# A gated attention and feed-forward block: GpSimd's subtraction for the third pair of row blocks, moved from the last attention slot into the first feed-forward unit

## What was changed

`y_lower(2)` of GpSimd's program is called behind `last_sum(0)`, the sum of the first feed-forward unit, and no longer in the slot of block 63. No other engine's program is changed, and what is computed is the same.

```diff
-                if last and e in (2, 4, 6):
+                if last and e in (2, 4):
                     y_lower(e // 2 - 1)
...
             last_sum(0)
+            y_lower(2)
             for U in range(NU):
```

## The program it belongs to

```python
def reference(x, ctx_1024, g_xattn, g_ffn, w_q, w_k, w_v, W1, b1, W2, b2):
    # attention: q = LN(x) w_q, k = ctx w_k, v = ctx w_v, causal softmax
    x = x + jnp.tanh(g_xattn[0]) * _L0_xattn_ref(_layernorm(x), ctx_1024, ctx_1024, w_q, w_k, w_v, 1)
    # feed-forward: gelu(LN(x) ternary(W1)^T + b1) ternary(W2)^T + b2
    x = x + jnp.tanh(g_ffn[0]) * _L0_ffn_ref(_layernorm(x), W1, b1, W2, b2)
    return x
```

## The kernel as it stood

| what | before |
|---|---|
| median of 3 runs | 1601.86 us |
| the profiled execution's own time | 1601.66 us |
| its span in the profile | 1599.9 us |
| TensorE matmul busy (PE) | 1571.4 us, 98% |
| VectorE busy (DVE) | 1093.0 us, 68% |
| ScalarE busy (ACT) | 811.7 us, 51% |
| GpSimd busy (POOL) | 477.7 us, 30% |
| mean granted TensorE clock | 0.995 |
| share of PE in the chain that ended last | 95% |

### Its profile

One profiled execution on the slowest core, in us unless ns is written; L12 is line 12 of the kernel. 1 busy time (PEld: TensorE's weight loads), 2 busy tenths in 40 slices (PEclk: granted clock), 3 DMA queues, 4 the chain that ended last, 5 costly groups with the idle time before them and its releaser, 6 DMA issues.

```text
span 1599.9 us, 26070 instructions
## 1 busy us (share of the span) xinstructions
PE 1571.4 (98%) x10028; PEld 980.5 (61%) x10028; DVE 1093.0 (68%) x1824; ACT 811.7 (51%) x1448; POOL 477.7 (30%) x468
## 2 busy tenths in 40 slices
PE   7799999999999999999999999999999999999998
PEld 4455556565656656565666666666666666666665
DVE  6665657668777878766567676766776677667654
ACT  2333434433333333333666666666666666666664
POOL 3211111111111111134143453444444453345320
PEclk9999999999999999999999999999999999999999
DMA  7437667554655655653322242223233333223110
GB/s 211 112 95 185 158 172 162 140 159 120 168 135 166 146 153 133 141 134 73 83 78 77 47 100 76 76 47 99 77 77 68 78 87 84 80 48 99 51 50 27
DMA packets 307532, 170.81 MB, mean 107 GB/s; under 512 B 268160, under 2 KB 268176, under 8 KB 306128
## 3 DMA queue, kind: packets, MB, share of 16 engines
q1 hardware_dynamic: 306512, 166.78, 42.2%
q10 hardware_dynamic: 720, 2.10, 0.4%
q0 software_dynamic: 176, 0.27, 0.1%
HBM read 70.53 MB, written 33.55 MB: 65 GB/s over the span
## 4 chain that ended last, share of the span: by engine, by line
PE 95%; DVE 1%; issue 1%; ACT 0%; DVEq 0%
PE s_ps L1243 14%; PE e_ps L1243 14%; PE s_ps L1308 12%; PE o_ps L1338 11%; PE t_ps L1270 10%; PE v_ps L1289 10%; PE t_ps L1187 7%; PE o_ps L1187 7%; PE v_ps L1187 7%; PE m_ps L1187 3%; PE e_ps L1338 0%; DVE wv_s L994 0%; DVE ctx_s L749 0%; ACT ctx_s L557 0%; DVE negmax L904 0%
## 5 line engine op out<-in xcount | busy, mean ns | idle before, releaser
L1046 DVE SCALAR_TENSOR_TENSOR v_s<-xnT,sc,v_s 128x512 f16<-128x512 f32 x256 | 238.5, 952 | 106.5 <-ACT v_s L674 106.5
L667 ACT ACTIVATE xnT<-tT,b_s 128x256 f32<-128x256 f32 x384 | 173.9, 500 | 182.5 <-DVE tT L1040 66.4
L1243 PE MATMUL s_ps<-w_s,v_s 128*128 128x512 f16 x1024 | 262.9, 379 | 0.0
L1243 PE MATMUL e_ps<-w_s,v_s 128*128 128x512 f16 x1024 | 262.8, 379 | 0.0
L567 ACT ACTIVATE p<-s_ps,ebias,esc 128x128 f32<-128x128 f32 (+3 forms) x64 | 53.2, 831 | 344.6 <-DVE ebias L908 344.6
L1308 PE MATMUL s_ps<-ctx_s,tT 128*128 128x512 f16 (+3 forms) x1152 | 197.7, 326 | 2.4 <-DVE tT L865 2.3
L1338 PE MATMUL o_ps<-v_s,pT 128*128 128x512 f16 x840 | 191.6, 379 | 0.0
L1270 PE MATMUL t_ps<-xnT,a_s 128*128 128x256 f16 x1488 | 174.1, 274 | 6.8 <-issue 6.5
L1289 PE MATMUL v_ps<-wv_s,ctx_s 128*128 128x512 f16 x768 | 177.7, 381 | 2.9 <-DVE v_s L872 2.9
L674 ACT ACTIVATE v_s<-xnT,sc 128x512 f16<-128x512 f32 x256 | 176.3, 712 | 7.5
L1243 PEld LDWEIGHTS e_ps<-w_s,v_s 128*128 128x128 f16 x1024 | 100.1, 98 | 121.0
(11 more groups left out here) (176 smaller groups left out, 2409.0 us busy)
## 6 DMA issues: line engine op xcount, KB each, us to landing
out_y<-x_ring SPq DMA_DIRECT2D x128, 256.0 KB, 2.2
x_ring<-in_x SPq DMA_DIRECT2D x64, 256.0 KB, 2.9
raw<-in_ctxT SPq DMA_DIRECT2D x7, 2048.0 KB, 7.8
raw<-out_y SPq DMA_DIRECT2D x44, 256.0 KB, 3.6
w_in<-in_w1T SPq DMA_DIRECT2D x16, 512.0 KB, 3.8
w_in<-in_w2T SPq DMA_DIRECT2D x16, 512.0 KB, 4.0
x_ring<-out_y SPq DMA_DIRECT2D x20, 256.0 KB, 3.4
raw<-in_ctxT SPq DMA_DIRECT2D x2, 1024.0 KB, 16.6
```

The costliest lines, as they stand in the source:

```text
L667: a.activation(g32n[:, j, half * 2 * P:(half + 1) * 2 * P], src, ACT.Gelu, bias=b1_s[:, f:f + 1], scale=1.0 / YN).then_inc(g_act, 1)
L1046: v.scalar_tensor_tensor(out=g_s[:, U % 2, j, LO], in0=g32n[:, j], scalar=col(C_SG), in1=g_s[:, U % 2, j, HI], op0=ALU.mult, op1=ALU.subtr ...
L1243: last_mm = mm(y_ps[i], g_s[:, U % 2, j, a, i * P:(i + 1) * P], w2_s[:, f, :], start=(U % UG == 0 and n == 0 and a == HI), stop=(U % UG == ...
```

## Measured

About level: a run takes 0.33% less time than it did.

| what | before | after |
|---|---|---|
| median | 1602.0 us (6 runs, 1600.83 to 1602.36) | 1595.84 us (6 runs, 1595.32 to 1597.61) |
| ratio | 1 | 0.9967, 95% interval 0.9954 to 0.9979 |
| the profiled execution's own time | 1601.66 us | 1597.61 us |
| its span | 1599.9 us | 1595.8 us |
| VectorE busy | 1093.0 us | 1090.3 us |

The medians differ by 6.2 us; the ratio of 0.9967 is 5.3 us of 1602.0, and its interval 3.4 to 7.4 us. GpSimd does the same work as before.

A forecast was written before the change was run, and what follows sets the result against it. The prediction took TensorE, busy for 98% of the span, to bound the kernel. Savings of 3.3 us of wait and 2.9 us of clock made 6.2 us, giving 1595.8 us, 8 in 10 between 1594.3 and 1598.6.

The forecast's parts named there:

- VectorE stands while GpSimd works: Last attention slot: the weight sums take 4.62 against 1.28 us because VectorE stands during GpSimd's subtraction, 3.34 us.
- The rival that the DMA transposes in that stretch were to blame: Last attention slot: transposes of p_s slow the weight sums, so the 3.9 us wait stays; slower given 0.03.
- TensorE waits some 0.6 us: Before the last weight sum releases TensorE: its wait falls from 3.9 to some 0.6 us, saving 3.3 us.
- The clock falls in the wait: Behind TensorE's 3.9 us wait: half clock slows two products and the last context product, costing 2.9 us.
- The sum: Whole kernel: 3.3 us of wait and 2.9 us of clock save 6.2 us, giving 1595.8 us.
- the clock term: Two products and the last context product at full clock instead of half save 0.85 + 0.87 + 1.18 = 2.9 us.
- The context product starts at 756.6 us: Last context product on TensorE: starts at 756.6 us, its transposed operand there at about 756.
- The moved 3.58 us: Behind GpSimd's first unit sum: the subtraction may stretch VectorE's low half, but TensorE has work queued ahead.
- The strongest way to slower: Sums slow for another cause, 3.9 us stay, moved subtraction holds a low half and TensorE 3.6 us: 1605.5 us; slower 0.03.

## Afterwards

### Why the prediction was right, and where it was thin

**The main cause.** The kernel went from 1602.0 to 1595.84 us because VectorE's weight sums, for which TensorE waits, no longer run beside GpSimd work that holds them. GpSimd's 3.6 us subtraction held VectorE's first two halves of the weight sums: the pair took 4.62 us before and 1.29 us after. TensorE waited 3.89 us for the last sum before and 0.56 us after. With the subtraction also done in the old place the pair took 4.63 us, the wait was 3.90 us and the time 1602.19 us: all of the gain was gone. With half of it there the wait was 2.20 us and the time 1598.67 us.

**VectorE stands while GpSimd works.** The prediction read the long duration of the sums (4.62 against 1.28 us) so, and this was right. In the meetings read from the traces, VectorE lost what the two overlapped less 0.13 to 0.21 us: 3.33 of 3.47 us with the whole subtraction, 1.63 of 1.79 us with half of it, 0.70 of 0.91 us for a low half in the new place. GpSimd's subtraction kept its 3.58 us beside the held sums. That looks like a lock and not like shared bandwidth. The Trainium skill, in "SBUF — State Buffer", section "SBUF: two separate sides", says this of a VectorE instruction with two SBUF inputs against a GpSimd instruction that reads SBUF: whichever starts first has the shared port pair for the whole instruction, and the other is blocked. The traces agree, with a loss 0.13 to 0.21 us short of the whole overlap: instructions with an operand in PSUM kept their 0.69 and 0.75 us beside GpSimd; writing the sums as scalar_tensor_tensor did not help (4.55 us against 1.21 us alone); and a subtraction that came second took 3.92 instead of 3.58 us. The rival that the DMA transposes in that stretch were to blame does not hold: they run in the same stretch in the kernel after (753.68 to 756.29 us), beside sums of 1.29 us.

**TensorE waits some 0.6 us, too little for the clock to fall, which saves 3.3 us.** Right: the wait was 0.56 us, the next product took 1.05 us and the granted clock there was 1.00. With TensorE kept busy through the wait by unread matmuls, so that the clock held, the stretch from unit 0's last product ahead of the wait to unit 1's first product took 11.87 us, and 8.53 us with the wait gone: 3.3 us in the traces. The medians of these two kernels, 1600.01 and 1595.84 us, lie 4.2 us apart; to the kernel with the moved subtraction done twice (1596.56 us) it is 3.4 us.

**The clock falls in the wait, and half speed costs 0.85 + 0.87 + 1.18 = 2.9 us.** The mechanism is right: with 16 unread matmuls in the wait the sums came as late as before, and the products behind took 1.05, 1.04 and 5.34 us instead of 1.89, 1.91 and 6.55 us. The size is the thin step. It was read from one execution. Three traces, each of another kernel, show three sizes: 2.9 us in the trace of before, 2.4 us in that with the sums in the other form (0.85 + 0.88 + 0.68, behind a wait of 4.96 us), 1.5 us in that with the subtraction in both places (0.85 + 0.62). By the medians with and without the unread matmuls it is 1601.44 - 1600.01 = 1.4 us, with an interval of 0 to 3.0 us. The Trainium skill, in "TensorE: Matmul & The Clock Gate", section "What's actually happening", says that the point of the change is not tied to the program and shifts from run to run; the three traces fit that, but there is only one of each kernel.

**The sum.** 1595.8 us was forecast and 1595.84 us measured, and the stretch named above went from 14.69 to 8.53 us in the traces, 6.16 us shorter for 6.2 us forecast. That the total agrees so closely is in part luck. Single executions of a kernel differ by more than a microsecond (1595.32 to 1597.61 us after), and the clock term alone ranges from 1.5 to 2.9 us in the traces. Against the 27 later runs of the kernel before (1601.44 us) the gain is 5.6 us, by the ratio it is 5.3 us, and the kernel with the moved subtraction done twice gained 4.9 us. All of these lie in the measured interval of 3.4 to 7.4 us; which is the truer mean is not settled. The forecast has a small slip of arithmetic: 1601.86 - 6.2 is 1595.7, not 1595.8.

**The context product starts at 756.6 us, with its transposed operand there at about 756.** The start has a slip too: 761.20 us, its start before, less the saved 3.3 + 0.85 + 0.87 us is 756.2 us. Measured from the same point it was so: the product started right behind the two before it, at 758.34 us in an execution that came 2.10 us later to the stretch, which is 756.24 us, with no wait for its operand.

**The moved 3.58 us cost nothing, though a low half of VectorE may stretch.** Right: one took 1.45 us, and TensorE waited for nothing there. With twice the subtraction in that place, 7.5 us of GpSimd, TensorE still had no new wait, its stretch took the same 8.53 us, and the ratio was 0.9971 against 0.9967. The strongest way to slower needed both another cause for the slow sums and a held low half that TensorE waits for, and neither came.

### What to carry to other kernels

An instruction's duration can hide a wait: when the same form takes several times longer in one place (4.02 against 0.68 us), look at what the other engines begin just before it, and take GpSimd work that reads SBUF away from VectorE instructions with two SBUF operands that the critical engine waits for. Move it to where VectorE's results have slack or where VectorE reads an operand from PSUM; the one other form of the instruction that was tried, with both operands still in SBUF, did not help. A wait of TensorE can cost more than its length: the one of 3.9 us did, the one of 2.2 us did not in its one trace. Price the slow clock behind it from several executions, or as a range, since one trace gave 2.9 us where the medians gave 1.4 us (0 to 3.0 us).

### What the runs showed of the hardware

- A held VectorE instruction counts as busy in the profile: the 3.3 us that it stood are part of its duration, and no idle time shows. VectorE's busy time fell by 2.7 us, 1093.0 to 1090.3 us, with the same work done.
- Beside GpSimd's subtraction both forms tried, tensor_tensor and scalar_tensor_tensor on two SBUF operands, lost 3.34 us, which I had not expected; instructions with an operand in PSUM lost nothing (0.69 and 0.75 us).
- Behind 3.9 us without matmuls TensorE was at a granted clock of 0.50, the 1.2 GHz level, and was back at 2.4 GHz at different points in the traces of before (inside the last context product) and of the kernel with the subtraction in both places (ahead of it); behind 2.2 us it was still at 1.00 in the one trace of it.
